# Moving the residual add of six tiles to VectorE, full-height down products, and one empty turn fewer

**Profiler page.** One profiled execution on the slowest core, in us unless ns is written; L12 is line 12 of the kernel. 1 busy time (PEld: TensorE's weight loads), 2 busy tenths in 40 slices (PEclk: granted clock), 3 DMA queues, 4 the chain that ended last, 5 costly groups with the idle time before them and its releaser, 6 DMA issues.

```text
span 466.2 us, 9116 instructions; the slowest of 8 cores (458.2 to 466.2 us)
## 1 busy us (share of the span) xinstructions
PE 407.6 (87%) x3256; PEld 268.2 (58%) x3256; DVE 345.3 (74%) x669; ACT 247.7 (53%) x588; POOL 200.5 (43%) x308
## 2 busy tenths in 40 slices
PE   0847888898666999999999999887999999999976
PEld 0432655656554655577676766555666656666643
DVE  1189779787768797988679966836766988998840
ACT  2412235453368565775597466667557566664320
POOL 2332426343335574676646533633224425564210
PEclk9956778887555788999999999999999999999987
DMA  5860000000000011313211211310032323333322
GB/s 107 193 186 1 0 3 1 3 2 1 2 0 0 2 34 35 68 36 52 53 35 34 63 40 36 36 34 1 0 38 50 75 58 71 68 79 90 91 59 55
DMA packets 60815, 20.92 MB, mean 45 GB/s; under 512 B 53073, under 2 KB 60514, under 8 KB 60770
## 3 DMA queue, kind: packets, MB, share of 16 engines
q1 hardware_dynamic: 60770, 20.34, 20.9%
HBM read 5.64 MB, written 2.10 MB: 17 GB/s over the span
## 4 chain that ended last, share of the span: by engine, by line
PE 53%; ACT 2%; issue 2%; DVE 1%; DMA 1%; POOL 1%; SPq 0%; ACTq 0%; DVEq 0%
PE banks L1259 20%; PE banks L1279 8%; PE banks L1351 6%; PE banks L1281 4%; PE banks L318 4%; PE banks L1291 3%; PE banks L1280 3%; PE banks L1322 2%; PE banks L1253 1%; PE banks L1292 1%; PE banks L1333 1%; DMA f_hT<-f_parts 1%; ACT f_xT L1385 0%; ACT L1409 0%; SPq L1173 0%
## 5 line engine op out<-in xcount | busy, mean ns | idle before, releaser
L1206 POOL TENSOR_TENSOR f_t<-f_t,f_inverse 128x256 f32<-128x256 f32 (+1 forms) x64 | 64.3, 1022 | 89.8 <-DVE f_inverse L1640 89.6
L1259 PE MATMUL banks<-gateT,f_xT 128*128 128x192 f16 (+1 forms) x384 | 68.9, 327 | 5.1 <-ACT f_xT L1385 5.1
L1259 PE MATMUL banks<-upT,f_xT 128*128 128x512 f16 (+1 forms) x384 | 64.9, 321 | 0.0
L1610 DVE SCALAR_TENSOR_TENSOR f_total<-f_magic,f_t 128x960 f32<-128x960 f32 (+2 forms) x38 | 39.3, 1035 | 24.9 <-ACT f_magic L1394 24.8
L1259 PEld LDWEIGHTS banks<-gateT,f_xT 128*128 128x128 f16 x384 | 34.4, 101 | 31.4 <-ACT f_xT L1385 6.9
L1385 ACT ACTIVATE f_xT<-banks 128x512 f16<-128x512 f16 x32 | 19.0, 595 | 55.1 <-PE banks L1253 55.1
L1259 PEld LDWEIGHTS banks<-upT,f_xT 128*128 128x128 f16 x384 | 35.7, 101 | 15.8 <-issue 2.5
L1588 DVE TENSOR_REDUCE f_scale<-f_t 128x60 f32<-128x960 f32 (+2 forms) x38 | 37.6, 989 | 4.1 <-ACT f_t L1421 1.5
L1409 ACT ACTIVATE f_silu<-banks,units 128x704 f32<-128x704 f32 x32 | 27.1, 847 | 23.1 <-PE banks L1259 22.5
L1625 DVE SCALAR_TENSOR_TENSOR f_on_grid<-f_magic,f_total 128x960 f16<-128x960 f32 (+2 forms) x38 | 38.0, 1000 | 0.6
L1394 ACT ACTIVATE f_magic<-f_t 128x256 f32<-128x256 f32 (+1 forms) x64 | 35.4, 593 | 1.2 <-POOL f_t L1206 1.2
(11 more groups left out here) (201 smaller groups left out, 877.7 us busy)
## 6 DMA issues: line engine op xcount, KB each, us to landing
x_res<-L_attn_a_x SPq DMA_DIRECT2D x4, 512.0 KB, 9.8
out<-x_res SPq DMA_DIRECT2D x8, 256.0 KB, 2.2
w_rows<-L_ffn_w_down SPq DMA_DIRECT2D x1, 704.0 KB, 13.6
w_rows<-L_ffn_w_gate SPq DMA_DIRECT2D x1, 640.0 KB, 10.8
w_rows<-L_ffn_w_up SPq DMA_DIRECT2D x1, 640.0 KB, 11.2
f_hT<-f_parts SPq DMA_TRANSPOSE x32, 2.7
w_magic<-f_parts SPq DMA_TRANSPOSE x32, 2.8
w_qkg<-L_attn_a_Wq SPq DMA_DIRECT2D x1, 128.0 KB, 3.8
```

Source lines behind the costliest of these rows:

```text
L1206: nc.gpsimd.tensor_tensor(t, t, broadcast(inverse[:, blocks].unsqueeze(2), [P, blocks.stop - blocks.start, QBLOCK]), ALU.mult).then_inc(t_ ...
L1259: last = nc.tensor.matmul(out[:, first:end], xT[:, n % 2, c], w[:, side, wc, first:end], start=j == 0, stop=j == len(passes) - 1)
L1610: nc.vector.scalar_tensor_tensor(total[:, past], magic[:, past], MAGIC, before[:, past], ALU.max, ALU.add).then_inc(summed, 1)
```

**Timings so far.**

| what | value |
|---|---|
| time, median of 3 runs | 465.0 us (464.98 to 470.26) |
| profiled execution, its own time | 468.03 us |
| its span on the slowest core | 466.2 us (cores: 458.2 to 466.2) |
| TensorE busy (share of the span) | 407.6 us (87%) |
| VectorE | 345.3 us (74%) |
| ScalarE | 247.7 us (53%) |
| GpSimd | 200.5 us (43%) |
| mean granted TensorE clock, the eight cores | 0.886 to 0.903 |
| products with zeros | x195, 27.1 us busy |

**Computes.**

```python
def fp4_quant_dequant(x):          # blocks of 16 along the last dim
    scale = max(abs(block)) / 6.0, at least 1e-12
    idx = searchsorted(_MID, abs(xb / scale))
    return _GRID[idx] * sign(xb) * scale

def ffn(x, w_gate, w_up, w_down):  # H = 256, I = 704
    gate = fp4_linear(x, w_gate); y = fp4_linear(x, w_up)
    return fp4_linear(silu(gate) * y, w_down)

def ssm(x, ...):                   # N = 16, 4 taps
    xc = depthwise_conv(x) + conv_b
    delta, B_in, C = split(xc @ Win + b_in)      # B_in, C: means of pairs
    dA = softplus(delta) * A;  A_bar = exp(dA)
    B_bar = (taylor(dA) if |A| < 1e-4 else (A_bar - 1) / A) * B_in
    h = scan(h = A_bar * h + B_bar)
    return C * h @ Wout + b_out

x = x + attn(layernorm(x));  x = x + ffn(layernorm(x))
x = x + ssm(layernorm(x));   x = x + ffn(layernorm(x))
```

**Modification.**

1. The 64-row chunk of the hidden values is multiplied at full height: the filled-up columns of the rounded down weights are zeros (a memset) where they were a copy.
2. For tiles 0 to 5 of the first pass, VectorE adds the residual while it evicts y (`scalar_tensor_tensor`), with no identity product and no eviction on ScalarE. For the other tiles ScalarE evicts y behind the magnitudes of the rounding.
3. The head statistics (`bn_stats`, `bn_aggr`) come later in VectorE's turn, and the reciprocal between the two factor products, of which only the second waits for the split.
4. Two empty turns (`GAP = 2`) where there were three; the scan in the step of its inputs, one turn sooner, and with it the pairs. The tap products and the pair products move to the next turn, between the down products and the transposes of x; the `Square` of the state space comes after the normalization on ScalarE.
5. Other counts of filler products, at other turns.

```diff
--- before.py
+++ after.py
@@ -237,9 +237,7 @@
                 broadcast(self.blocks(self.scale, j)[:, i * per_row:(i + 1) * per_row].unsqueeze(2), [P, per_row, QBLOCK]),
                 ALU.mult, ALU.mult)
         if j == 2:
-            last.then_inc(self.rounded, 1)
-            dve.wait_ge(self.rounded, 2 * j + 3)
-            last = nc.vector.tensor_copy(self.down[:, :, k:], self.down[:, :, k - self.again:k])
+            last = nc.vector.memset(self.down[:, :, k:], 0.0)
         last.then_inc(self.quantized, 1)
 
     def turn_rounds(self):
@@ -981,15 +979,14 @@
     HSIDE = -(-inter // P)
     HC = 2 * HSIDE
     whole = inter // P
-    rest = inter - whole * P
-    assert 2 * rest == P and HSIDE * P <= W
+    assert HSIDE * P <= W
     BANK = banks.shape[2]
     edge = inter - BANK
 
     H_BEHIND, Y_BEHIND = 3, 6
     STORE = 2
 
-    GAP = 3
+    GAP = 2
     turns = 2 * tiles + GAP
 
     N, TAPS, rows = ssm.N, ssm.taps, ssm.rows
@@ -1009,7 +1006,7 @@
     LOG_STEP = [(u + 1) * per_half + PROJECT_BEHIND for u in range(2 * sequences)]
     SOFT_STEP = [step + 1 for step in LOG_STEP]
     B_STEP = [step + 1 for step in SOFT_STEP]
-    SCAN_STEP = [step + 1 for step in B_STEP]
+    SCAN_STEP = B_STEP
     PAIRS = per_half // 2
     PAIR_STEP = [step + 1 + i for step in SCAN_STEP for i in range(PAIRS)]
 
@@ -1088,10 +1085,14 @@
     scan_step, gated_ready, pair_done, pair_added = (
         sem("scan_step"), sem("gated_ready"), sem("pair_done"), sem("pair_added"))
 
-    PARTS_IDLE = {3: 8, 4: 4, 5: 3, 10: 4, 11: 3, 12: 2, 16: 16, 17: 8, 18: 10, 21: 8, 22: 20, 23: 16, 24: 12, 25: 9, 27: 5,
-                  35: 12, 36: 12, 37: 12}
-    GATE_IDLE = {1: 18, 2: 7, 3: 6}
-    NORM_IDLE = {}
+    VECTOR_ADDS = 6
+
+    def added_on_vector(n):
+
+        return n < VECTOR_ADDS
+
+    PARTS_IDLE = {3: 10, 5: 5, 6: 7, 22: 8, 24: 14, 26: 8, 34: 8, 35: 20, 36: 20}
+    GATE_IDLE = {1: 18, 2: 7, 3: 6, 19: 12, 20: 12, 22: 4}
 
     span = (-3, turns + Y_BEHIND - 1)
     CLEARED = 6
@@ -1260,6 +1261,11 @@
                                         start=j == 0, stop=j == len(passes) - 1)
             return last
 
+        def low_products(hT):
+            for c in range(HSIDE):
+                last = nc.tensor.matmul(y_ps, hT[:, c], downT_low[:, c], start=False, stop=c == HSIDE - 1)
+            last.then_inc(y_done, 1)
+
         def feed_forward(k):
             x, h = k - 2, k - Y_BEHIND
             if x == 0:
@@ -1275,10 +1281,14 @@
                 wait_some(pe, y_added, through(h - 1))
                 hT = hT_two[(through(h) - 1) % 2]
                 for o in range(2):
-                    for c in range(whole):
+                    for c in range(HSIDE):
                         nc.tensor.matmul(y_ps, hT[:, o * HSIDE + c], downT[:, c], start=o + c == 0, stop=False)
-                    nc.tensor.matmul(y_ps, hT[0:rest, o * HSIDE + whole], downT[0:rest, whole], start=False, stop=False)
-                nc.tensor.matmul(y_ps, ident_y, tile(h), start=False, stop=False)
+                if not added_on_vector(h):
+                    nc.tensor.matmul(y_ps, ident_y, tile(h), start=False, stop=False)
+                if not live(x):
+                    low_products(hT)
+            state_space_project(k - 1)
+            state_space_pair(k)
             idle_products(nc, zeros, idle_ps, PARTS_IDLE.get(x, 0))
             if live(x):
                 pe.wait_ge(parts_ready, 2 * slots_through(x))
@@ -1286,10 +1296,8 @@
                 wait_some(pe, xT_ready, through(x - 1))
                 wait_some(pe, s_normT_ready, heads_before(k))
                 transpose_x(x)
-            if live(h):
-                for c in range(whole):
-                    nc.tensor.matmul(y_ps, hT[:, c], downT_low[:, c], start=False, stop=False)
-                nc.tensor.matmul(y_ps, hT[0:rest, whole], downT_low[0:rest, whole], start=False, stop=True).then_inc(y_done, 1)
+            if live(h) and live(x):
+                low_products(hT)
             if live(x):
 
                 if x == 1:
@@ -1305,11 +1313,8 @@
                 project(x, upT, up_ps, 0, edge).then_inc(gate_done, 1)
                 project(x, upT, up_ps, edge, inter).then_inc(up_done, 1)
             else:
-                idle_products(nc, zeros, idle_ps, NORM_IDLE.get(x, 0))
                 state_space_transpose(k)
             state_space_bias(k)
-            state_space_project(k)
-            state_space_pair(k + 1)
 
         def state_space_pair(k):
             if k in PAIR_STEP:
@@ -1383,15 +1388,15 @@
                 act.wait_ge(xT_done, through(n))
                 wait_some(act, up_done, through(n - 2))
                 nc.scalar.activation(xT[:, p], xT_ps[:, 0:2 * DC], ACT.Identity).then_inc(xT_ready, 1)
-            n = k - Y_BEHIND
-            if live(n):
-                act.wait_ge(y_done, through(n))
-                nc.scalar.activation(tile(n), y_ps, ACT.Identity, scale=units[:, 2:3]).then_inc(y_added, 1)
             if slot_live(k - 1):
                 wait_some(act, rounded, slots_through(k - 2))
                 for i, (_, cols) in enumerate(slot_pieces(k - 1)):
                     act.wait_ge(t_ready, pieces_through(k - 2) + i + 1)
                     nc.scalar.activation(magic[:, cols], t_all[:, 1 - p, cols], ACT.Abs, scale=MAGIC).then_inc(magic_ready, 1)
+            n = k - Y_BEHIND
+            if live(n) and not added_on_vector(n):
+                act.wait_ge(y_done, through(n))
+                nc.scalar.activation(tile(n), y_ps, ACT.Identity, scale=units[:, 2:3]).then_inc(y_added, 1)
             state_space_projections(k)
             state_space_evict(k)
             if k + 3 < tiles:
@@ -1420,6 +1425,7 @@
                 wait_some(act, summed, slots_through(k - 1))
                 nc.scalar.activation(t_all[:, 1 - p, inter:W], tile(n), ACT.Identity, bias=shift[:, 1 - p:2 - p],
                                      scale=rstd[:, 1 - p:2 - p]).then_inc(norm_ready, 1)
+            state_space_taylor(k)
             state_space_logarithms(k)
             if k + 3 >= tiles:
                 row_sums(k + 3)
@@ -1486,6 +1492,9 @@
 
                 wait_some(act, gated_ready, u)
                 nc.scalar.activation(decay, soft, ACT.Exp, scale=a_neg[:], bias=decay_bias[:]).then_inc(decay_ready, 1)
+
+        def state_space_taylor(k):
+            if k in SOFT_STEP:
                 nc.scalar.activation(taylor, soft, ACT.Square, scale=square_scale[:], bias=square_bias[:]).then_inc(taylor_ready, 1)
 
         def state_space_evict(k):
@@ -1587,6 +1596,11 @@
                 wait_some(dve, split_ready, slots_through(k - 2))
                 nc.vector.tensor_reduce(scale[:, p, s], by_block(t[:, cols]), AX_X, ALU.max,
                                         apply_absolute_value=True).then_inc(peaks, 1)
+            n = k - Y_BEHIND
+            if live(n) and added_on_vector(n):
+                dve.wait_ge(y_done, through(n))
+                nc.vector.scalar_tensor_tensor(tile(n), y_ps, units[:, 2:3], tile(n),
+                                               ALU.mult, ALU.add).then_inc(y_added, 1)
             if k in SOFT_STEP:
                 u = SOFT_STEP.index(k)
                 dve.wait_ge(log_ready, u + 1)
@@ -1600,20 +1614,15 @@
             scan_inputs(k)
             scan(k)
             i = head_tile(k, 0)
-            if i is not None:
-                dve.wait_ge(y_added, i + 1)
-                wait_some(dve, s_stats, i)
-                nc.vector.bn_stats(s_bn[:], x_tile(i)).then_inc(s_bn_ready, 1)
             if late:
                 dve.wait_ge(magic_ready, pieces_through(k - 1))
                 wait_some(dve, rounded, slots_through(k - 2))
                 nc.vector.scalar_tensor_tensor(total[:, past], magic[:, past], MAGIC, before[:, past],
                                                ALU.max, ALU.add).then_inc(summed, 1)
             if i is not None:
-                dve.wait_ge(s_bn_ready, i + 1)
-                wait_some(dve, s_rstd_ready, i - 1)
-                wait_some(dve, s_norm_ready, i - 1)
-                nc.vector.bn_aggr(s_mv[:, i % 2], s_bn[:]).then_inc(s_stats, 1)
+                dve.wait_ge(y_added, i + 1)
+                wait_some(dve, s_stats, i)
+                nc.vector.bn_stats(s_bn[:], x_tile(i)).then_inc(s_bn_ready, 1)
             if k in PAIR_STEP:
                 j = PAIR_STEP.index(k)
                 dve.wait_ge(pair_done, j + 1)
@@ -1624,20 +1633,27 @@
                 wait_some(dve, parts_ready, 2 * slots_through(k - 2))
                 nc.vector.scalar_tensor_tensor(on_grid[:, past], magic[:, past], MAGIC, total[:, past], ALU.max,
                                                ALU.subtract).then_inc(rounded, 1)
+            if i is not None:
+                dve.wait_ge(s_bn_ready, i + 1)
+                wait_some(dve, s_rstd_ready, i - 1)
+                wait_some(dve, s_norm_ready, i - 1)
+                nc.vector.bn_aggr(s_mv[:, i % 2], s_bn[:]).then_inc(s_stats, 1)
```

(10 more changed lines are left out.)

**After the run.** The edit saved 5.5% of the run time.

The changed kernel takes 441.59 us (median of 4 runs, 440.91 to 442.8) against 466.85 for the kernel before (4 runs, 464.98 to 470.26). The ratio is 0.945, with a 95% interval of 0.938 to 0.952: 5.5% faster. The forecast was 445.5 us, range 438 to 456. In some executions of the experiments further down the four cores of one die ran at a lower clock than the others; such executions are left out of the times and ratios given, and the trace of the first experiment, which is of one, is read on the other die.

A forecast was written before the change was run, and what follows sets the result against it. The prediction took TensorE to bound the kernel where the change acts. Its terms, 7 + 3.5 + 3 + 6 + 2 - 2 = 19.5 us, brought 465 us to about 445.5 us, range 438 to 456.

The forecast's parts named there:

- TensorE sets the pace: Where the change acts, TensorE is the limit: busy for all of 65.00 us in the first pass, 40.00 in the second.
- Full height saves 0.2 us at each of three places in a turn, 0.5 with loss; 7 us in the first pass and 3.5 in the second: Half-height products made full height: some 0.2 us less at three places a turn; 7 us first pass, 3.5 us second.
- VectorE caps the second pass at a gain of 0.25 us a turn: Second feed-forward pass: VectorE nearly fills its turn, waiting only 0.20 us, so 0.25 us over 14 turns, 3.5 us.
- Six adds on VectorE save 3 us: Six identity products of 0.63 us leave TensorE for adds on VectorE; part lost in narrow early turns, 3 us saved.
- The empty turn saves 6 us, since the real products move together: Between the passes: one empty turn less saves 6 us, about what TensorE idles there; the real products remain.
- The scan in one step costs 2 us: Scan and its gating in one VectorE step with the inputs: about 0.5 us lost four times, 2 us.
- Shorter filler at the start of the second pass gives 2 us: Start of the second pass: shorter filler there saves 2 us more.

The follow-up runs named there:

- the first experiment: The changed kernel with the sixth chunk of each down product multiplied at 64 rows again; ratio to the kernel before 0.965 (0.959 to 0.971).

**Why the prediction was right in its time, and wrong in two of its terms.**

The main cause of the 5.5%, the largest of several, is that TensorE no longer changes between 128-row and 64-row products inside the down products. Full height put alone into the kernel before made the time from the first down product to the end 12.4 us shorter (289.6 to 277.2), and 64 rows put back into the changed kernel made it 9.5 us longer (261.6 to 271.1, ratio to the kernel before 0.965 against 0.945). The whole change is worth 28.0 us on that measure, on the slowest cores; the second cause is the order of eviction, rounding and low products, 7.6 us. The time landed in the range in part by luck: the gain forecast was 19.5 us, the measured one 25.3, and it is made up of other parts than the forecast sum.

Point by point:

- *TensorE sets the pace.* Right. Its busy time fell by 25.4 us and the span by 26.9, at the same 87%.
- *Full height saves 0.2 us at each of three places in a turn, 0.5 with loss; 7 us in the first pass and 3.5 in the second.* The mechanism was right and the sum near: 10.5 forecast, 9.5 to 12.4 measured, and a first-pass turn with full height alone took 8.38 us instead of 8.89. But the three places were not the right ones. Two of them paid, 0.41 us together, and the identity product behind them 0.09 more; the third, the low products, stayed at 0.85 us since the projections behind them wait for ScalarE's copy of x. With the 64-row products side by side, so that the height changes half as often in the high block, each turn took 0.21 us less than with them apart: it is the change that costs.
- *VectorE caps the second pass at a gain of 0.25 us a turn.* For full height alone that is what happened, 6.92 to 6.74 us. The whole change reached 6.46. ScalarE's new order is part of that: with the old order of eviction and magnitudes the same turns took 6.63. The rest, VectorE's own order, was not tried alone.
- *Six adds on VectorE save 3 us.* Near: a turn with the add there takes 7.94 us, one with the identity product 8.38, so 0.44 us six times is 2.6 us, an estimate, as the adds were not tried alone. The 0.63 us that the forecast read in the chain are 0.53 from start to start in TensorE's timeline, and 0.44 where no 64-row product stands ahead. VectorE had the room, with 1.0 us of waits left in such a turn.
- *The empty turn saves 6 us, since the real products move together.* Wrong, this is the step that failed. The stretch between the passes did shrink, by 6.7 us against the same kernel with three empty turns; the next five turns grew by 5.9. Net 0.4 us on the slowest cores, and on five of eight cores the kernel with three empty turns was even some 2 us shorter. The idle time of TensorE around the empty turns was taken for a thing that goes with the turn; but with one turn less the state-space work stands beside full turns, and comes back as longer ones. The longest of the five took 10.7 us: TensorE waited 1.60 us there for VectorE, and its granted clock fell to 0.57 behind the wait.
- *The scan in one step costs 2 us.* Right in direction and near in size: moving it a turn later again, with three empty turns, gained 1.8 us by the stretches of the slowest cores, and some 4.5 by the kernels' times (433.5 us against 437.7 and 438.3).
- *Shorter filler at the start of the second pass gives 2 us.* Not tried alone. Shorter filler in the first pass, which the sum left out, gave 1.6 us: three turns that had 4, 3 and 2 filler products took 9.5, 9.4 and 9.3 us where their neighbours took 8.9, and with full height alone they were still 0.6, 0.5 and 0.4 above theirs.
- *Left out of the sum: the order on ScalarE and the place of the low products.* This was the second miss, in the other direction. The kernel before evicted y ahead of the magnitudes of the next rounding, and in the last turns put the low products behind the filler. That closes a ring through TensorE, ScalarE and VectorE. The old order of both put back cost 7.6 us on the slowest core, 4.2 of them in the last turns, and on most of the others some 6 and 2.8. The chain of waits before showed it: three ScalarE evictions of y stand in its last 25 us.

```profile
444.04 0.02 ACT x_res L1389
459.28 0.48 ACT x_res L1389
463.11 0.47 ACT x_res L1389
```

So two errors, 5.6 us too much for the turn and 7.6 us too little for the order, cancelled, and that was luck. Full height alone (12.4), the old order taken away (7.6), the adds (2.6) and the first-pass filler (1.6) make 24.2 of the 28.0 us. The other 3.8 us are the net of the tap products moved, VectorE's order, the second-pass filler, the empty turn and the scan; of these only the last two were tried alone (0.4 gained and 1.8 lost). Adding up single parts like this takes them as independent, which no run here shows. The kernel with three empty turns and the later scan was shorter than the changed one on every core, by 1.5 us between the slowest; the intervals of their ratios overlap (0.924 to 0.944 and 0.938 to 0.952), so it is likely, and not settled, that these two parts of the change cost time.

**What to carry to other kernels.**

Here a contraction that does not fill the last chunk was cheaper filled up with zeros than cut short, as full products stand around it; where it must stay short, put the short products side by side. On an engine that runs in program order, ask of each wait what stands behind it: an eviction that waits for the end of a turn should stand behind whatever the next turn needs. An empty turn in a pipeline is only as long as the work in it: price its removal over the turns that take that work in, not over the gap. And read a stretch on all cores before giving it a price: here the slowest core was not always like the others.

**What the runs showed that I had not expected.**

The change of height costs 0.1 us in either direction: twelve products took 1.72 us with four changes, 1.51 with two, 1.31 with none. With two changes, ten full products took 1.19 us to the start of the first short one, and two short ones 0.32 to the start of the next group, each group some 0.1 more than at the 0.11 us a product of the block without changes.

Two other places showed how a short idle time costs twice. After TensorE had waited 1.60 us for VectorE, six products took 1.30 us instead of 0.82, at a granted clock of 0.57; with the 64-row products back the same wait was 0.58 us and the products behind it kept their pace. After 1.95 us of waiting for a DMA twelve products took 2.56 us instead of 1.48, at a granted clock of 0.55. 2.56 us for twelve products of 256 columns is 213 ns each, the lower clock of 1.2 GHz. The Trainium skill, TensorE: Matmul & The Clock Gate, Part 1, says that a throttled state is the default and activity releases it; that fits these rows. On the slowest cores the granted clock was 0.98 in the last stretch of the changed kernel, 0.93 with the old eviction order and the same filler, and 0.85 before.
